# First convolution of a graph network: which engine copies the turned exponentials out of PSUM

## What was changed

In the first convolution the tuple of groups that ScalarE copies is all seven, and VectorE copies none; the later convolutions keep the old split. ScalarE copies groups 0 and 1 ahead of its logarithms, 2 and 3 behind them, and 4, 5 and 6 between the two halves of the exponentials. TensorE's order is as before; it waits for ScalarE's count of copies where it waited for VectorE's.

```diff
--- before.py
+++ after.py
@@ -1173,10 +1173,11 @@
 
     with phase(nc, f"c{l}") as ph:
         weights = keep["conv"][l % 2]
+        BY_SCALAR, BY_VECTOR = (tuple(range(NG)), ()) if l == 0 else ((0, 2, 4, 6), (1, 3, 5))
         kT, qT = ph.sb("kT", [P, NP]), ph.sb("qT", [P, NP])
         q_st = [ph.sb(f"q_st{u}", [P, P]) for u in range(3)]
         res = ph.sb("res", [P, NC, F])
-        sm = Softmax(nc, ph, dram, l, ring=3, buffers=3, unroll=3, ahead=2, counts=(l == 0), whole=False)
+        sm = Softmax(nc, ph, dram, l, ring=3, buffers=3, unroll=3, ahead=2, counts=(l == 0), by_scalar=BY_SCALAR, by_vector=BY_VECTOR, whole=False)
         joined, scaled = ph.sb("joined", [P, 3, F]), ph.sb("scaled", [P, F])
         den, stats, moments = ph.sb("den", [P, 1]), ph.sb("stats", [P, 6]), ph.sb("moments", [P, 3, 2])
         variance, last_variance, power = (ph.sb(n, [P, 1]) for n in ("variance", "last_variance", "power"))
@@ -1495,12 +1496,16 @@
                     if l == 0 and sm.has(c + 3):
                         sm.vector_logs(dve, c + 3, hf)
 
-                sm.vector_odd(dve, c, 1)
+                def odd(g):
+                    if g in BY_VECTOR:
+                        sm.vector_odd(dve, c, g)
+
+                odd(1)
                 peak(0)
-                sm.vector_odd(dve, c, 3)
+                odd(3)
                 peak(1)
                 logs(0)
-                sm.vector_odd(dve, c, 5)
+                odd(5)
                 if i > 1:
                     finish(earlier(2), i - 2, stage_steps(earlier(2), 0))
                 peak(2)
@@ -1558,18 +1563,23 @@
                 sm.scalar_exp(act, 0, 0, hf)
 
             def body(c, i, earlier):
-                sm.scalar_even(act, c, 0)
+                def even(*groups):
+                    for g in groups:
+                        if g in BY_SCALAR:
+                            sm.scalar_even(act, c, g)
+
+                even(0, 1)
                 if l == 0 and sm.has(c + 3):
                     sm.scalar_logs(act, c + 3)
-                sm.scalar_even(act, c, 2)
+                even(2, 3)
                 if sm.has(c + 3):
 
                     act.wait_ge(scored, (c + 1) * NS)
                     stage(c + 3, i + 3)
                 if sm.has(c + 1):
                     sm.scalar_exp(act, c + 1, i + 1, 0)
-                sm.scalar_even(act, c, 4)
-                sm.scalar_even(act, c, 6)
+                even(4, 5)
+                even(6)
                 if sm.has(c + 1):
                     sm.scalar_exp(act, c + 1, i + 1, 1)
                 sm.scalar_sums(act, c, i)
```

## What the kernel has to compute

```python
def transformer_conv(h, src, dst, Wq, bq, Wk, bk, Wv, bv, Ws, bs):
    q = h @ Wq + bq
    k = h @ Wk + bk
    v = h @ Wv + bv
    logits = jnp.sum(q[dst] * k[src], axis=-1) / jnp.sqrt(d)
    m = jax.ops.segment_max(logits, dst, num_segments=n)
    e = jnp.exp(logits - m[dst])
    s = jax.ops.segment_sum(e, dst, num_segments=n)
    a = e / s[dst]
    agg = jax.ops.segment_sum(a[:, None] * v[src], dst, num_segments=n)
    return agg + h @ Ws + bs
```

## Baseline

| | before |
|---|---|
| time, median of 3 runs | 4136.4 us (4128.84 to 4138.24) |
| the profiled execution's own time | 4134.32 us |
| its span | 4132.5 us |
| mean granted TensorE clock | 0.816 |
| TensorE busy (matmul) | 2815.5 us, 68% |
| VectorE busy | 2993.9 us, 72% |
| ScalarE busy | 1274.8 us, 31% |
| GpSimd busy | 1959.6 us, 47% |

### Its profile

The page is one execution under the profiler, slowest core; times in us unless marked ns, Lnnn a source line. Parts: engine busy times, 40 slices in busy tenths (PEclk is TensorE's granted clock), DMA queues, the critical chain, the costliest instruction groups (busy, mean ns, idle before and its releaser), DMA issues. The chain is left out here.

```text
span 4132.5 us, 61567 instructions
## 1 busy us (share of the span) xinstructions
PE 2815.5 (68%) x19315; PEld 2045.5 (49%) x19315; DVE 2993.9 (72%) x5272; ACT 1274.8 (31%) x2116; POOL 1959.6 (47%) x2041
## 2 busy tenths in 40 slices
PE   1365555655534777899999999716676667776397
PEld 1243333433312444566666666415566656666265
DVE  8477777787524799867677677436878777787897
ACT  0111111111111576645455455201111111111386
POOL 6677777777750144200100011077777777771300
PEclk9867777787655799999999999756778878787698
DMA  5367766676622688544344244054656565662253
GB/s 203 85 157 175 175 171 171 159 174 169 156 57 97 252 323 307 207 173 152 113 156 155 109 156 155 1 92 79 120 110 120 113 118 110 120 120 56 92 202 117
DMA packets 735930, 596.91 MB, mean 144 GB/s; under 512 B 484833, under 2 KB 675102, under 8 KB 712278
## 3 DMA queue, kind: packets, MB, share of 16 engines
q1 hardware_dynamic: 462404, 389.89, 33.4%
q0 software_dynamic: 62080, 138.85, 12.2%
q10 hardware_dynamic: 211282, 66.03, 6.6%
HBM read 393.96 MB, written 200.61 MB: 144 GB/s over the span
## 5 line engine op out<-in xcount | busy, mean ns | idle before, releaser
L523 POOL DMA_INDIRECT ms_got_s<-table_src,ms_st_src x782 | 798.1, 1021 | 249.0 <-issue 238.2
L1822 POOL DMA_INDIRECT sh_got_s<-sheaf_src,sh_st_src x782 | 773.5, 989 | 243.3 <-issue 237.7
L1043 PE MATMUL c_pa<-c_esT,c_v 128*64 128x128 f32 (+1 forms) x5000 | 400.9, 287 | 79.1 <-DVE c_esT L1114 61.6
L1100 DVE CUSTOM_DVE_ANT_0 c_xs<-c_pa,c_logs 128x1024 f32<-128x1024 f32 (+1 forms) x400 | 379.7, 967 | 85.1 <-PE c_pa L1312 46.0
L2004 PE MATMUL sh_pin<-ident,sh_term 128*128 128x128 f32 x3200 | 414.7, 297 | 26.3 <-DVEq L1920 26.3
L2004 PEld LDWEIGHTS sh_pin<-ident,sh_term 128*128 128x128 f32 x3200 | 412.1, 214 | 28.3 <-DVEq L1920 28.3
L1233 POOL TENSOR_SCALAR c_variance<-c_moments 128x1 f32<-128x1 f32 x100 | 76.5, 765 | 684.3 <-DVE c_moments L1467 684.1
L1043 PEld LDWEIGHTS c_pa<-c_esT,c_v 128*64 128x64 f32 (+1 forms) x5000 | 277.8, 138 | 219.1 <-issue 119.2
L1025 PE MATMUL c_pa<-ident,c_xs 128*128 128x128 f32 x2500 | 375.6, 290 | 3.7 <-DVE c_res L1421 2.9
L1309 PE MATMUL c_pa<-c_kT,c_q_st 64*128 64x512 f32 (+1 forms) x800 | 342.9, 544 | 31.4 <-DVE c_peaks L1100 30.3
L653 PE MATMUL ms_pc<-ms_hot_l,ms_hot_x 128*125 128x256 bf16 (+1 forms) x1408 | 208.1, 309 | 199.0 <-DVE ms_hot_l L557 198.5
(11 more groups left out here) (377 smaller groups left out, 5114.9 us busy)
## 6 DMA issues: line engine op xcount, KB each, us to landing
c_logs<-logs SPq DMA_DIRECT2D x75, 1562.5 KB, 6.4
prefix<-ms_sums SPq DMA_DIRECT2D x44, 1792.0 KB
logs<-c_logs SPq DMA_DIRECT2D x25, 1562.5 KB, 9.7
at_logs<-logs SPq DMA_DIRECT2D x25, 1562.5 KB
runs<-ms_out_t ACTq DMA_DIRECT2D x200, 128.0 KB
sh_cont<-cont SPq DMA_DIRECT2D x100, 256.0 KB
sums<-sh_out_t ACTq DMA_DIRECT2D x100, 256.0 KB
ms_seq<-in_dst_seq SPq DMA_DIRECT2D x200, 64.1 KB
```

What stands on the lines that cost most here:

```text
L523: pool.indirect_dma_start(got_s[u][:, i, q, :], None, dram["table_src"], bass.IndirectOffsetOnAxis(st_src[u][:, i, q:q + 1].bitcast(U32), ...
L1043: ins = pe.matmul(self.pa[lo:lo + F, 7, 0:P], self.v[0:m, k, :], self.esT[0:m, k, :], start=(k < 2), stop=(k >= NC - 2), tile_position=(0, ...
L1100: dve.tensor_tensor_reduce(xs[:, lo:lo + m], scores(b, lo, m), logs[:, lo:lo + m], 1.0, -3e38, ALU.add, ALU.max, self.peaks[:, b:b + 1]).t ...
L1822: pool.indirect_dma_start(got_s[r][:, 4 * i + k, :], None, dram["sheaf_src"], bass.IndirectOffsetOnAxis(st_src[u][:, i, k:k + 1].bitcast(U ...
```

## Timing with the edit

New time over old: 1.0058, so slower.

The changed kernel takes 4154.1 us (median of 5 runs, 4152.6 to 4159.3) against 4133.8 us before (5 runs, 4123.6 to 4138.2): a ratio of 1.0058, 95% interval 1.0045 to 1.0071. It is 20 us slower, though it took 75 copies off VectorE.

What follows compares the result with a forecast made beforehand. VectorE was taken to bound the first convolution, with a second chain just as long; removing copies gains nothing there, and the lower TensorE clock adds 21 times 0.8, 17 us: 4153 us, range 4124 to 4178.

Steps and rivals of the forecast that it cites:

- By VectorE's busy time some 45 us could go: First convolution: three copies of about 686 ns leave VectorE per chunk, 2.06 us, some 45 us over 21 chunks by busy time.
- A second chain is as long: From subtraction's end through logarithms, group 2's eviction, sums and scores to the third peak: 6.9 us, unshortened; period near 15.1 us.
- ScalarE's added 1.8 us come out of its waiting.: In each first-convolution chunk, ScalarE's added 1.8 us of copies come out of its 3.9 us of waiting.
- TensorE's two idle times, for the copies of group 1 and of group 2, merge into one of about 4.1 us.: TensorE's waits of 2.87 and about 1.3 us become one of about 4.1 us after turn 4, ended by group 2's eviction.
- With the fall in most chunks I estimate 16.3 us a chunk for 15.5 today, 21 times 0.8 is 17 us.: TensorE's clock falls in most first-convolution chunks, right on the chain: 16.3 us against about 15.5, in all 17 us slower.
- The way to the other side: Clock falls no more often; 21 chunks at 15.1 us gain 0.4 us each: 4128 us; faster by over 0.2% given 0.17.

Runs made afterwards that it cites:

- the kernel with VectorE's copies: Kernel before plus, per chunk of the first convolution, 11 unread products ahead of the sums of group 1 and 4 ahead of group 2's; 4131.6 us, ratio 0.9995.

## Afterwards

### Why the prediction was right in direction and size, and where it was off

The terms: a chunk is one pass of the loop, over 128 target nodes; in 21 of the 25 VectorE subtracts counts for a later chunk, of which ScalarE takes the logarithms. TensorE turns (transposes) a row's exponentials in groups 0 to 6 ("turn"), another engine copies each group to SBUF, and TensorE multiplies it with v ("sums"). VectorE takes the peak of each of four blocks of scores, and the third peak needs the scores of block 2.

The main cause of the 20 us: with VectorE's copy of group 1 gone, TensorE waits once for 4.40 us in nearly every chunk of the first convolution instead of 2.87 us and then up to 1.3 us. The granted clock falls from 1.00 to about half in that wait (0.51 in the stretch behind it) and is back only 4.5 us after the wait ends, and the work in between (sums of group 2, turn 5, sums of group 3, turn 6, scores of block 2) is what the third peak on VectorE waits for: 5.24 us instead of 3.29. Chunks take 17.07 us where they would take 15.1. With 15 products that nobody reads put into the wait, in a kernel otherwise as changed, the clock stayed at 1.00, the chunks took 15.1 us and the time was 4130.6 us, against 4134.1 us for the kernel before beside it.

- "By VectorE's busy time some 45 us could go" (2.06 us a chunk, which over 21 chunks is 43): the prediction named this sum and refused it, rightly. The copies did go (VectorE's busy time fell by 48 us) and not one microsecond of the end with them.
- "A second chain is as long: subtraction, logarithms, eviction of group 2, sums, scores, third peak." Shown. With the clock held up in both, the kernel with VectorE's copies and the kernel without them have chunks of 15.1 us, and in either the peak comes 6.9 us after the subtraction's end. VectorE waits 0.2 us before it in the one and 2.25 us in the other: its 2.06 us became idle time, as forecast.
- "ScalarE's added 1.8 us come out of its waiting." Held, with less to absorb. With groups 3 and 5 alone moved, two thirds of the added work, the time was 4134.5 us (ratio 1.0013, 0.9996 to 1.0030). All three copies together added 35 us to ScalarE's busy time (1274.8 to 1309.9 us) over 25 chunks, 1.4 us a chunk. Between the two kernels with the clock held up, ScalarE's wait for the subtraction went from 3.87 to 2.74 us a chunk, and 0.2 us of waiting for turns went with it.
- "TensorE's two idle times, for the copies of group 1 and of group 2, merge into one of about 4.1 us." It was 4.40 us. Group 1 alone is to blame for it: moved by itself it gives the same 4.40 us, and the first convolution lasts 475.7 us against 475.3 with all three moved.
- "With the fall in most chunks I estimate 16.3 us a chunk for 15.5 today, 21 times 0.8 is 17 us." This term was mis-sized, at both ends. The chunks of before averaged 15.79 us, not 15.5. And 20 of the 21 changed ones took 17.0 to 17.1 us, as the lower clock covers nearly the whole chain in them; the 21 average 16.97 us. The prediction had this price in hand: in its own example the third peak came 2.1 us later where the chain ran at the lower clock, which on 15.1 us gives 17.2. What made the average before so much lower is that the lower clock seldom covered the whole chain there: 4 chunks paid 2.0 to 2.4 us for it, and 8 only 0.5 to 0.7 us. In a chunk of 15.56 us the sums of group 2 took 1.12 us instead of 0.66 and turn 5 was fast again. The change made the dear kind the rule.
- The true difference is 1.18 us a chunk, 24.8 us in all. That the total came within about 1 us of the forecast 4153 is in part luck: in the profiled runs the rest of the first convolution took 1.1 us less and all other code, which is the same, 4.3 us less, which leaves 19.4 us; and the median of before went from 4136.4 us (3 runs) to 4133.8 us (5 runs).
- The way to the other side, "the joined idle time does not lower the clock more often, all chunks run at 15.1 us", did not happen: the mean clock was below 1.00 in all 21 chunks, against 13 before.

The Trainium skill, page "TensorE: Matmul & The Clock Gate", section "HAM oscillation — how this bites in real kernels", tells of a loop in which each step's wait sends the engine back to its half rate, so that every burst of products starts slow. The trace agrees in 19 of the 21 chunks: the sums behind the wait ran at the lower rate, in one of them at 0.51 of full against 1.00 ahead of the wait. In the second chunk they still ran at the upper one, and the clock fell just behind them. The remedy told there is to put the work of the loop together so that the waits go; here bringing work together made one long wait out of two short ones.

### What to carry to other kernels

Before an engine is relieved, find the second chain of the same length: here ScalarE's logarithms waited for VectorE, VectorE's peak waited for TensorE with 0.16 us of idle time, and with a wait that short on the busiest engine another chain arrived at the same moment. Then ask what the change does to TensorE's waits one by one, not to their sum: here a wait removed from one place lengthened the next, from at most 1.3 to 4.40 us, and the work just behind it ran at half clock. What that costs depends on how much of the chain the slow stretch covers: 0.5 us a chunk where it was the sums of one group, 2 us where it was all of it.

### What the runs showed of the hardware that was not expected

A single wait of 2.87 us was followed by the lower clock in some chunks and not in others of the same kernel. In the kernel before, the mean clock was 1.00 in 8 chunks and below it in 13. In 12 of those 13 (all but the first) turns 3 and 4, which lie between the two waits, already took 1.20 to 1.97 us instead of 1.09. So the fall came ahead of the second wait, and was not caused by it. In the chunk whose subtraction began at 1430.84 us the clock was 1.00 up to the end of the first wait, and 0.63 in the 3 us behind it:

```profile
1430.84:1434.91 4.07, 1.21 (x12) 0.42 (x8) 4.07 (x4) 0.61 (x1) 3.82 (x2) 1.00 1.00 332
1434.91:1437.90 2.99, 2.44 (x16) 1.87 (x16) 2.45 (x4) 2.99 (x4) 0.10 (x1) 0.63 0.97 414
```

Because turns 3 and 4 took 1.85 us in this chunk, the second wait was only 0.56 us, against 1.32 us where the clock stayed up.

The joined wait of 4.40 us made the fall regular: from the third chunk on, 19 in a row took 17.06 to 17.08 us (the last 17.03) with a mean clock of 0.80. Yet such a wait did not always end at the lower clock. With group 1 alone moved, one chunk (subtraction at 1600.79 us) waited 4.41 us at a clock of 1.00, ran the sums of group 2 in 0.66 us, and only then fell to 0.50; it took 16.66 us. And a wait of 2.87 us could cost as much as the joined one: with groups 3 and 5 moved, the chunk whose subtraction began at 1599.95 us had no longer wait than that and ran nearly everything from the sums of group 2 to the scores of block 2 at the lower level, as four chunks of the kernel before did:

```profile
1607.02 1.12 PE L1043 MATMUL c_pa<-c_esT,c_v 128*64 128x128 f32 x8 [0.44 <-ACT c_esT L1064]
...
1612.25 1.22 DVE L1100 CUSTOM_DVE_ANT_0 c_xs<-c_pa,c_logs 128x1024 f32<-128x1024 f32 x1 [3.59 <-PE c_pa L1310]
```

And products that nobody reads, 15 a chunk, paid for themselves: in the changed kernel they took 3.5 us of TensorE's time a chunk and gave back 1.95.
